# Two attentions kept on chip: 32-row FP32R stacks in place of 75-row bf16 stacks from memory

## The diff under test

Each attention becomes one block of instructions with its projections inside, and a class `Attend` holds what both share. q and k are split into two FP32R parts (`hi`, `lo`), and constant selection matmuls build, for each head, a stack of 24 rows (hi, hi, lo against hi, lo, hi) and two shift rows in PSUM, which ScalarE copies out; four heads of a group lie 32 partitions apart. No part of q, k or v goes to memory. A maximum takes up to 1024 keys in one VectorE reduction over two PSUM banks. The negated maxima go into a wide, otherwise zero tile, are transposed, and are added onto the q stack. The mixed rows are transposed, inverted and scaled with queries on partitions, transposed back, and projected once for all groups. Exponentials are 512 wide, one for each head, out of three banks. The causal block multiplies its down and up weights on chip first, so the latents are not formed; the layer norm takes a square root of ScalarE and a centering matmul. The weight quantiser for the MLP runs its GpSimd part in one go.

```diff
-PARTS = 3
-STACK = PARTS * PARTS * HD
+STACK = 3 * HD
+SHIFT = 2
+LEAD = 4
...
+        A.units = [(j, qt, 2 * (qt + 1) * P if causal else SEQ) for qt in range(CH // P) for j in (2, 0, 3, 1)]
...
+        A.QS = sb("QS", [P, NGRP, A.qblocks * CH], F32R)
+        A.KS = sb("KS", [P, A.kgroups, SEQ], F32R)
...
+        A.pM = [ps(f"pM{v}", [P, 2, CH]) for v in range(2)]
+        A.pS = [ps(f"pS{v}", [P, CH]) for v in range(3)]
+        A.pZ = ps("pZ", [P, CH])
...
-                mm = pe.matmul(pM[at % 2][:, 0:width], QS[:, qb, g, j, qt * P:(qt + 1) * P],
-                               KS[:, kg, min(j, KH - 1), kh * CH:kh * CH + width], start=True, stop=not diagonal)
...
+                rows = slice(32 * j, 32 * j + STACK)
...
+                    mm = pe.matmul(A.pM[at % 2][:, k, 0:w], A.QS[rows, g, A.q_cols(qb, qt)],
+                                   A.KS[rows, min(g, A.kgroups - 1), k * CH:k * CH + w], start=True, stop=not (last and A.causal))
+                    if last and A.causal:
+                        mm = pe.matmul(A.pM[at % 2][:, k, w - 2 * P:w], A.ident_b[:, :], A.mask[:, 1], start=False, stop=True)
...
+            elif kind == "turn":
+                pe.wait_ge(A.neg_ready, n + 1)
+                free(at)
+                for t in range(CH // P):
+                    mm = pe.transpose(A.slot(at)[:, t * P:(t + 1) * P], A.neg_wide[:, n % 2, t], A.ident[:, :])
...
+            for i in range(QT):
+                c0 = A.first_col[i]
+                for h in range(GRP):
+                    beside(h)
+                    s = GRP * (n * QT + i) + h
+                    rows = slice(32 * h, 32 * h + STACK + SHIFT)
+                    if s > 2:
+                        pe.wait_ge(A.exps, s - 2)
+                    mm = pe.matmul(A.pS[s % 3][:, c0:CH], A.KS[rows, kg, i * P:(i + 1) * P],
+                                   A.QS[rows, g, qb * CH + c0:(qb + 1) * CH], start=True, stop=not A.causal)
...
+                    act.activation(A.PT[:, GRP * (i % 2) + h, c0:CH], A.pS[s % 3][:, c0:CH], ACT.Exp).then_inc(A.exps, 1)
...
-                        act.activation(PT[:, (2 * i + h) % 4, :, c0:CH], pS[h][:, :, c0:CH], ACT.Exp).then_inc(exps, 1)
...
+                dve.tensor_reduce(heads[:, n % 2, qt, j, STACK:STACK + 1],
+                                  A.pM[at % 2][:, :, :].rearrange("p k n -> p (k n)")[:, 0:width],
+                                  AX.X, ALU.max, negate=True).then_inc(A.ring_read, 1)
...
-                dve.tensor_reduce(row_max[:, j * QSLOT + qt, kh:kh + 1], pM[at % 2][:, 0:width], AX.X, ALU.max).then_inc(max_read, 1)
...
+                pe.matmul(banks[x % 4][:, :], sel[rows, 2 * s], hi[rows, u, s], start=True, stop=False)
+                pe.matmul(banks[x % 4][:, :], sel[rows, 2 * s + 1], lo[rows, u, s], start=False, stop=True).then_inc(stack_ps, 1)
...
-            sp.dma_start(q_parts[:, 0].rearrange("a f n -> f a n"), q_hml[:, :, :]).then_inc(stored, 16)
...
-                        sp.dma_start(QS[r:r + PARTS * HD, qb, g], part.partition_broadcast(PARTS)).then_inc(q_loaded[g], 16)
```

More of the change, by code:

```diff
@@ L126, in project_heads @@
-        parts_stored, v_stored = sem2("parts_st"), sem2("v_st")
+        sel = sb("sel", [P, SELS, P], F32R)
+        sel_f = sb("sel_f", [P, SELS * P])
+        ones_rows = C.ones_rows
+        A.wo = sb("wo", [P, P])
+        A.bo = sb("bo", [P, 1])
+        pA = [A.pM[0][:, u] for u in range(2)]
+        pQ = [A.pM[1][:, u] for u in range(2)]
+        pK = [A.pS[u][:, :] for u in range(2)]
+        pV = [A.pS[2][:, :], A.pZ[:, :]]
+        banks = [A.pS[2], A.pZ, A.pS[0], A.pS[1]]
+        stacks = [(1, 0, 0), (0, 0, 0), (1, 0, 1)]
@@ new lines, in full_attention @@
+        for g in range(1, NGRP):
+            stacks += [(1, g, 0), (1, g, 1), (0, g, 0)]
+        stacks += [(0, g, 1) for g in range(NGRP)]
+        x_loaded, center_loaded, ident_loaded, w_loaded = sem2("x_l"), sem("center_l"), sem("ident_l"), sem("w_l")
+        sel_loaded, wo_loaded, later_loaded = sem("sel_l"), sem("wo_l"), sem("later_l")
+        eps_set, v_cleared, neg_cleared, sel_ready = sem("eps_set"), sem("v_clr"), sem("neg_clr"), sem("sel_r")
+        cen_ps, cen_ready, sq_ready, var_ps, std_ready, rs_ready, rs_spread, xn_ready = (
+            sem2(n) for n in ("cen_ps", "cen_r", "sq_r", "var_ps", "std_r", "rs_r", "rs_spr", "xn_r"))
@@ L128, in cols, with stacks_of @@
+        qkv_ready, vn_ready, squares_ready, ms_ps, rms_ready, rinv_ready = (
+            sem2(n) for n in ("qkv_r", "vn_r", "squares_r", "ms_ps", "rms_r", "rinv_r"))
+        wide_ready, rms_spread = sem("wide_r"), sem("rms_spr")
+        qkn_ready, split_hi, split_lo, stack_ps, stacked = (sem(n) for n in ("qkn_r", "split_hi", "split_lo", "stack_ps", "stacked"))
         def cols(u):
             return slice(u * CH, (u + 1) * CH)
-        def square_cols(u):
-            return sqqk[:, u].rearrange("p s n -> p (s n)")
+        def stacks_of(qb, g):
+            return 1 + max(stacks.index((1, g, 0)), stacks.index((1, g, 1)), stacks.index((0, g, qb)))
@@ L134, in project_heads @@
+        halves = [(u, s) for u in range(2) for s in (1, 0)]
         block = ctx.enter_context(nc.Block())
@@ L137, in _ @@
         def _(sp):
[L138 to L144, removed]
@@ L152, in _ @@
[L152 to L158, removed]
+            sp.dma_start(XR[:, cols(0)], d["x_t"][:, cols(0)]).then_inc(x_loaded[0], 16)
@@ L165, in _ @@
                 pe.wait_ge(x_loaded[u], 16)
-                pe.matmul(pA[u][:, :], ones_mean[:, :], XR[:, cols(u)], start=True, stop=True).then_inc(mean_ready[u], 1)
+                pe.matmul(pA[u], center[:, :], XR[:, cols(u)], start=True, stop=True).then_inc(cen_ps[u], 1)
+            pe.wait_ge(ident_loaded, 32)
             for u in range(2):
@@ L169, in _ @@
                 for t in range(CH // P):
-                    mm = pe.matmul(pA[u][:, t:t + 1], sq[:, u, t * P:(t + 1) * P], ones_mean[:, 0:1], start=True, stop=True)
-                mm.then_inc(var_ready[u], 1)
+                    mm = pe.matmul(pQ[u][:, t:t + 1], sq[:, u, t * P:(t + 1) * P], ones_mean[:, 0:1], start=True, stop=True)
+                mm.then_inc(var_ps[u], 1)
             for u in range(2):
-                pe.wait_ge(diag_ready[u], 1)
-                pe.matmul(pA[u][:, :], ones[:, :], rs_diag[:, u], start=True, stop=True).then_inc(rs_spread[u], 1)
+                pe.wait_ge(rs_ready[u], 1)
+                pe.wait_ge(cen_ready[u], 1)
+                for t in range(CH // P):
+                    mm = pe.matmul(pA[u][:, t * P:(t + 1) * P], rs[:, u, t:t + 1].to_broadcast([P, P]), ident[:, :], start=True, stop=True)
+                mm.then_inc(rs_spread[u], 1)
             pe.wait_ge(w_loaded, 16 * 5)
@@ L187, in _ @@
                 pe.wait_ge(squares_ready[u], 1)
[L188 to L194, removed]
-                    for t in range(CH // P):
-                        mm = pe.matmul(dst[:, t * P:(t + 1) * P], rinv_wide[:, u, s, t], ident[:, :], start=True, stop=True)
-                mm.then_inc(rms_spread[u], 1)
+                for s in range(2):
+                    for t in range(CH // P):
+                        k = s * CH // P + t
+                        mm = pe.matmul(pQ[u][:, k * HEADS:(k + 1) * HEADS], sqqk[:, u, s, t * P:(t + 1) * P],
+                                       head_mean[:, :], start=True, stop=True)
@@ new lines, in _, with stack @@
+                mm.then_inc(ms_ps[u], 1)
+            for x, (u, s) in enumerate(halves):
+                pe.wait_ge(wide_ready, x + 1)
+                for t in range(CH // P):
+                    mm = pe.matmul((pQ[u], pK[u])[s][:, t * P:(t + 1) * P], rinv_wide[:, u, s, t], ident[:, :], start=True, stop=True)
+                mm.then_inc(rms_spread, 1)
+            pe.wait_ge(sel_ready, 1)
+            pe.wait_ge(vn_ready[0], 1)
+            pe.wait_ge(vn_ready[1], 1)
+            def stack(x):
+                s, g, u = stacks[x]
+                rows = slice(32 * g, 32 * g + 32)
+                pe.wait_ge(split_lo, halves.index((u, s)) + 1)
+                if x > 3:
+                    pe.wait_ge(stacked, x - 3)
+                pe.matmul(banks[x % 4][:, :], sel[rows, 2 * s], hi[rows, u, s], start=True, stop=False)
+                pe.matmul(banks[x % 4][:, :], sel[rows, 2 * s + 1], lo[rows, u, s], start=False, stop=True).then_inc(stack_ps, 1)
@@ new lines, in _ @@
+            ring = A.pe_ring(pe, stacked, stacks_of)
+            for x in range(3):
+                stack(x)
+            pe.wait_ge(qkn_ready, 4)
+            x = 3
+            for u in range(len(A.units) + LEAD):
+                for k in range(A.pieces(u % len(A.units))):
+                    next(ring)
+                if x < len(stacks):
+                    stack(x)
+                    x += 1
+            pe.wait_ge(stacked, len(stacks))
+            pe.wait_ge(v_cleared, 2)
+            pe.wait_ge(wo_loaded, 32)
@@ L215, in _ @@
             dve.wait_ge(w_loaded, 16 * 5)
```

(195 more changed lines are left out.)

923 lines of the change are left out of this document (341 added, 582 removed).

## What the kernel has to compute

```python
# block 1, x (4, 1024, 128), 16 heads of 8 (behind a layer norm)
qkv = x @ Wqkv.T + bqkv
q = _rmsnorm(q, wq); k = _rmsnorm(k, wk)
attn = softmax(einsum('bqhd,bkhd->bhqk', q, k))
z = einsum('bhqk,bkhd->bqhd', attn, v)
x = x + z @ Wo.T + bo
...
# block 3, (behind a layer norm), one k and one v of width 8 for 16 heads, causal
c = x @ Wc_down                  # 128 -> 64
q = c @ Wq_up ; k, v = split(c @ Wkv_up)
x = x + softmax(mask(q k^T / sqrt(8))) v @ Wc_proj
```

## Where the time went without the edit

| what | value |
|---|---|
| time, median of 3 runs | 1559.54 us (1557.54 to 1567.33) |
| profiled execution, slowest core | span 1553.7 us |
| PE, DVE busy | 1298.8 us (84%), 1207.3 us (78%) |
| ACT, POOL busy | 923.5 us (59%), 847.1 us (55%) |
| granted clock, mean of the slowest core | 0.901 |

### One profiled run, no edit

How to read it: one execution, slowest core, us unless ns; L and a number is a source line. 1 busy time by engine, 2 the same in 40 slices (tenths; PEclk the granted TensorE clock), 3 DMA queues, 4 the chain that set the end, 5 groups by cost and what they waited for, 6 DMA issues and landing times. The chain is left out here.

```text
span 1553.7 us, 32268 instructions; the slowest of 8 cores (1544.8 to 1553.7 us)
## 1 busy us (share of the span) xinstructions
PE 1298.8 (84%) x12093; PEld 828.8 (53%) x12093; DVE 1207.3 (78%) x1958; ACT 923.5 (59%) x1583; POOL 847.1 (55%) x479
## 2 busy tenths in 40 slices
PE   6087999975789999999999999999999997559954
PEld 4011222223567777777777777777777775214422
DVE  3385777617999999999999999999999993356435
ACT  2114565653667777777777777777777772204612
POOL 0122242016888788878887888788777760000001
PEclk8557899996999999999999999999999998658965
DMA  1322000014245343544454445444543331010000
GB/s 40 95 63 48 2 1 2 1 33 126 69 97 120 90 96 97 121 94 99 96 122 98 98 97 123 97 101 101 123 83 83 83 83 27 14 36 18 3 1 7
DMA packets 250667, 108.38 MB, mean 70 GB/s; under 512 B 230015, under 2 KB 235727, under 8 KB 250098
## 3 DMA queue, kind: packets, MB, share of 16 engines
q1 hardware_dynamic: 250322, 105.73, 29.4%
q0 software_dynamic: 192, 0.59, 0.1%
HBM read 77.55 MB, written 28.13 MB: 68 GB/s over the span
## 5 line engine op out<-in xcount | busy, mean ns | idle before, releaser
L1509 POOL TENSOR_TENSOR lt_rn<-lt_ssg,lt_mhalf 128x16 f32<-128x16 f32 x96 | 279.4, 2911 | 26.3 <-DVE lt_ssg L1609 21.0
L633 DVE TENSOR_REDUCE att_row_max<-att_pM 128x1 f32<-128x512 f32 x352 | 218.7, 661 | 89.1 <-PE att_pM L452 70.5
L1517 POOL TENSOR_TENSOR lw_rot_c<-lw_qn,lt_tab_g 128x1024 f32<-128x1024 f32 x96 | 228.5, 2380 | 83.7 <-DVE lw_qn L1616 71.6
L563 ACT ACTIVATE att_PT<-att_pS 128x1024 f32<-128x1024 f32 (+3 forms) x192 | 167.2, 915 | 112.3 <-PE att_pS L531 83.9
L452 PE MATMUL att_pM<-att_KS,att_QS 75*128 75x512 bf16 x352 | 154.2, 446 | 82.3 <-DMA att_KS<-att_ones_row 37.3
L1616 DVE TENSOR_TENSOR lw_qn<-lt_raw,lt_rn 128x1024 f32<-128x1024 f32 x96 | 190.0, 1979 | 7.7 <-POOL lt_rn L1509 7.7
L1187 PE MATMUL lt_pP<-lw_w_hi,lt_x_hi 128*128 128x512 f32 x288 | 144.6, 502 | 17.3 <-ACT lt_sq L1367 7.5
L452 PEld LDWEIGHTS att_pM<-att_KS,att_QS 75*128 75x128 bf16 x352 | 35.3, 102 | 226.2 <-DVE att_row_max L633 125.9
L1365 ACT ACTIVATE lt_raw<-lt_pP 128x512 f32<-128x512 f32 x192 | 117.2, 611 | 56.7 <-PE lt_pP L1189 52.8
L581 POOL CAST att_shift_parts<-att_shift 16x128 bf16<-16x128 f32 x12 | 3.4, 280 | 269.9 <-DVE att_shift L643 269.9
L1627 DVE TENSOR_TENSOR lt_rot_s<-lw_qn,lt_tab_g 128x512 f32<-128x512 f32 x192 | 147.0, 806 | 0.8
(11 more groups left out here) (281 smaller groups left out, 2747.0 us busy)
## 6 DMA issues: line engine op xcount, KB each, us to landing
lw_v_blk<-lt_v SPq DMA_DIRECT2D x384, 128.0 KB, 4.5
lt_v<-lt_v_sb SPq DMA_DIRECT2D x48, 512.0 KB, 5.4
lw_stage<-l_wqkv SPq DMA_DIRECT2D x30, 256.0 KB
att_QS<-q_parts SPq DMA_DIRECT2D x36, 96.0 KB
lw_w_o<-l_wo SPq DMA_DIRECT2D x6, 512.0 KB, 6.8
att_KS<-k_parts SPq DMA_DIRECT2D x12, 192.0 KB
lw_w<-l_w SPq DMA_DIRECT2D x6, 341.0 KB, 7.0
lw_w<-l_w SPq DMA_DIRECT2D x6, 192.0 KB, 7.2
```

Source lines behind the costliest of these rows:

```text
L563: act.activation(PT[:, (2 * i + h) % 4, :, c0:CH], pS[h][:, :, c0:CH], ACT.Exp).then_inc(exps, 1)
L633: dve.tensor_reduce(row_max[:, j * QSLOT + qt, kh:kh + 1], pM[at % 2][:, 0:width], AX.X, ALU.max).then_inc(max_read, 1)
L1509: pool.tensor_tensor(rn[:, side], ssg[:, side], mhalf[:, :].to_broadcast([P, LH]), ALU.pow).then_inc(rn_ready, 1)
L1517: pool.tensor_tensor(rot_c[:, side], qn[:, side], bcast_mid(tab_g[:, 0, side, :], LH), ALU.mult).then_inc(rot_c_ready, 1)
```

## On the chip

Change in run time: +5.8%.

The kernel became slower: 1651.31 us (median of five runs, 1649.27 to 1681.69) against 1559.54 us; the ratio of the undisturbed runs is 1.0575, with a 95% interval of 1.0542 to 1.0608. The profiled execution grew from 1553.7 to 1647.5 us.

The account below looks back on a forecast made before the run. The prediction took idle TensorE stretches before the first scores, then TensorE's pace in the attention loops, as the bound. Gains of 29 + 19 + 5 + 32 + 4 = 89 us gave 1470 us, between 1435 and 1515.

Parts of the forecast that it names:

- the idle stretches: Ahead of both attentions' first exponentials: removing the q, k, v memory round trip gains 29 us, then about 32 with the latent stage.
- The tails: End of each attention: about 5 us gained in the first without its DMA inversion, 4 us in the second.
- the price of the loops: Attention loops: FP32R matmuls cost no more than bf16, 0.23 us apart at 512 columns; first loop 3.1 us a tile.
- The second step that failed: Second (causal) attention's loop: kept unchanged in the sum, though its masks change the array's shape each time.
- the way to slower: 96 attention tiles: ten 32-row/full-height changes each, draining TensorE 0.3 us, add 288 us, time near 1760 us; chance slower 0.05.
- The 19 us expected from the first loop: First attention's loop: 64 tiles at 3.1 us instead of 3.4, spreading and per-group projection matmuls gone, 32-row stacks may overlap.
- the room: First attention's loop: four 512-wide exponentials (about 0.6 us each) and two 1024-wide maxima (at most twice 0.68 each) still fit.

## Looking back

### Why the prediction was wrong

The prediction was 1470 us, between 1435 and 1515, and the kernel took 1651.31 us.

- **That the idle stretches would go** was right, and sized a little low. The first exponential of the first attention was expected 29 us earlier and came 43.4 us earlier; the causal attention's way to its first one was expected 32 us shorter and became 36.6 us shorter. The tails were expected to give 5 and 4 us and gave 0.3 and 2.1: the last product with v, the transposes and the projection, at the half clock, took about as long as the way with the DMA inversion had.
- **The step that failed is the price of the loops.** The prediction took the FP32R matmuls at 0.23 us for 512 columns, read from the local layers, and 3.1 us for a tile of 128 keys. That reading is of 128-row matmuls at full clock. The new matmuls use 24 or 26 of the 128 rows, and with them TensorE was granted 0.50 to 0.54 of its clock, close to the lower of its two levels (1.2 GHz), in windows where it was busy 38.60 and 39.26 of 40 us. The first attention's 64 tiles took 280.8 us instead of the 198 forecast and the 220.2 of before.
- **The second step that failed is in the causal attention**, whose loop was expected to stay as it was. The prediction saw that its masks change the array's shape each time and gave that no price in its sum. The loop took 189.8 us instead of 73.8, 116.0 us lost. Each head's score matmul of 26 rows is followed by a mask matmul of 128, and each pair of changes loses an estimated 0.40 us at the half clock. Drains of 0.3 us for every change stood in the prediction only as the way to slower, at 5%. Their size was near: with 128-row matmuls put between the short ones, all of one type, 0.72 us passed from one to the next instead of 0.43. They were too rare in the first attention, which has no masks, to make the 288 us that it named. The Trainium skill, page "TensorEngine Tiling (Array Packing)", section "Key Properties", states that changing the tiling mode drains the engine; the trace agrees, with those 0.72 us instead of 0.43.
- **The main cause of the slowdown is the short rows.** With all 128 rows in the same matmuls the changed kernel took 1491.78 us instead of 1651.31, 0.954 of the time before, and the clock was 1.0 in the first attention's loop from 200 us on and in nearly all of the causal loop. With 26 instead of 75 rows in the first attention of the kernel before, nothing else added, the clock between 200 and 320 us fell from 1.0 to between 0.50 and 0.54, and the kernel took 1658.85 us instead of 1564.1. The short rows cost in two ways of about the same size. Where no masks are, they cost 49.9 us in the first attention (376.6 against 326.7) and 28.9 us in the causal one (154.5 against 125.6, with the masks left out of both, one run each). This is the lower clock and the changes of height at the products with v, net of what short matmuls gain by running side by side; how it divides among these is not shown. And the masks cost 91.7 us beside short matmuls against 12.9 beside full ones, 78.8 us more, of which some 64 us are changes of shape and lost overlap. The Trainium skill, page "TensorE: Matmul & The Clock Gate", section "What's actually happening", says that "activity releases the throttle". The trace agrees only in part: TensorE was busy 98% of a window and stayed near the lower level.
- **The 19 us expected from the first loop did not come with all rows either.** Its 64 tiles then took 221.7 us, against 220.2 before, and 3.3 us each between 200 and 280 us, where the clock was 1.0, not the 3.1 forecast. Part of the rest is that the clock was 0.78 to 0.90 up to 200 us; what else is in it stays open.
- **VectorE and ScalarE had the room** that was claimed: the 1024-wide maximum took 1.22 us (at most 1.36 was allowed) and the 512-wide exponential 0.60, and both waited for TensorE.

The sum in stretches: 43.4 and 36.6 us gained ahead of the loops, 0.3 and 2.1 at the tails, 60.6 and 116.0 lost in the loops, 0.4 gained elsewhere; together 93.8 us lost in the profiled executions.

### What to carry to other kernels

The price of a matmul read from one stage holds for another only if the array is filled alike: ask how many of the 128 rows work, and what clock the stage will be granted, before columns are counted. A shorter contraction saves no column time (at the full clock 26-row matmuls of 512 columns started 0.23 us apart, as 128-row ones did) and can cost a factor of two on everything that TensorE does around it. And keep matmuls of different heights apart: a 128-column mask between 26-row matmuls costs more in changes than in its own work (0.40 against 0.11 us, an estimate at the half clock).

### What the hardware showed that was not expected

- Cutting operands shorter slowed even matmuls that were not touched: the eight instructions of a product with v took 1.07 us in the kernel before and 1.94 us when only its neighbours had been cut to 26 rows.
- Work of full height added to a stretch at the half clock did not lift it: with 352 extra 128-row matmuls the windows of 40 us in the first attention show 0.50 to 0.54, and the kernel took 1909.99 us. What share of full-height work would do is open.
- The half clock is not bound to the short rows one to one. On core 0 of the changed kernel the same loop was granted 0.93 from 220 to 240 us, behind four 128-row transposes, with 106 matmuls in that window instead of 80 in the one before; the eight instructions of a product with v took 1.06 us there and 1.94 just before. Then it fell back to 0.50.
- Matmuls of different row groups do overlap, but gave less than the lower clock took. In the changed kernel four short ones of 512 columns, from 200.96 to 202.17 us, took 1.2 us, where four in turn take 1.7 us at the half clock and 0.9 us at full clock:

```profile
200.96 0.79 PE L177 MATMUL att_pM<-att_KS,att_QS 24*128 24x512 f32 x1
...
200.96 0.79 PE L239 MATMUL att_pS<-att_QS,att_KS 26*128 26x512 f32 x2
...
201.55 0.62 PE L177 MATMUL att_pM<-att_KS,att_QS 24*128 24x512 f32 x1
```
